# Two-layer attention kernel: in the even late steps from 24 on, the values directly behind the scores

## The diff under test

In the even late steps whose batch n-3 is turned by VectorE (24, 26, 28 and 30), TensorE's list has `values(n - 2)` directly behind `scores(n)`; before, the turns of units 2 and 3 of batch n-1 stood between them. `values(n - 2)` keeps its waits: the exponentials of its batch and the normalisation of batch n-3. The other engines' lists are the same.

```diff
             def late_step(n):
                 m, odd = divmod(n, 2)
                 scores(n)
+                front = not odd and by_dve(n - 3)
+                if front:
+
+                    values(n - 2)
                 if n > LATE and by_pe(n - 3):
                     o_back(n - 3)
                 turn(n - 1, 2)
                 turn(n - 1, 3)
-                values(n - 2)
+                if not front:
+                    values(n - 2)
                 if n == LAST:
                     turn(n, 0)
                     values(n - 1)
```

## The program it belongs to

```python
def _self_attn(x, mask, ...):            # layer 0, after _layer_norm(tgt, g1, be1)
    score = einsum('bshd,bthd->bhst', q, k) / sqrt(HD) + (1.0 - mask[:, None]) * -1e9
    p = softmax(score)
    return einsum('bhst,bthd->bshd', p, v).reshape(b, s, d) @ Wo.T + bo
tgt = tgt + _self_attn(tgt1, ...)
tgt = tgt + (memory @ Wg.T + bg)
ff = relu(_layer_norm(tgt, g2, be2) @ W1.T + b1) @ W2.T + b2
x = tgt + ff
# layer 1: query = x, key_value = ctx
attn = softmax(Q @ K.T / sqrt(8))
x = (attn @ V) @ W_o.T + b_o + query
return (x - mean) / sqrt(var + 1e-5) * gamma + beta
```

## Baseline

| | |
|---|---|
| time, median of 3 runs | 221.77 us (221.46 to 221.92) |
| the profiled execution | 221.6 us, its span 219.8 us |
| TensorE (PE) busy | 209.8 us, 95% of the span |
| VectorE (DVE) busy | 176.8 us, 80% |
| GpSimd (POOL) busy | 178.4 us, 81% |
| ScalarE (ACT) busy | 141.7 us, 64% |
| share of TensorE in the chain that ended last | 86% |

### One profiled run, no edit

How to read it: one execution, slowest core, us unless ns; L and a number is a source line. 1 busy time by engine, 2 the same in 40 slices (tenths; PEclk the granted TensorE clock), 3 DMA queues, 4 the chain that set the end, 5 groups by cost and what they waited for, 6 DMA issues and landing times.

```text
span 219.8 us, 7312 instructions
## 1 busy us (share of the span) xinstructions
PE 209.8 (95%) x2348; PEld 163.3 (74%) x2348; DVE 176.8 (80%) x1304; ACT 141.7 (64%) x310; POOL 178.4 (81%) x229
## 2 busy tenths in 40 slices
PE   7879999999999999999999999999999999999972
PEld 7547777797779877887778777987777777677851
DVE  3699999798789786895869854786779898999973
ACT  3577565975767757855666567857665658575633
POOL 7799889998899888986887768768877979797940
PEclk9999999999999999999999999999999999999997
DMA  6605063000000000000000000000000101010002
GB/s 185 199 13 157 31 210 125 4 1 27 0 15 16 0 27 3 3 24 3 25 3 0 25 3 16 13 3 28 0 28 3 48 4 48 7 47 3 3 25 95
DMA packets 7814, 8.09 MB, mean 37 GB/s; under 512 B 1632, under 2 KB 7136, under 8 KB 7776
## 3 DMA queue, kind: packets, MB, share of 16 engines
q1 hardware_dynamic: 7488, 7.35, 10.4%
q10 hardware_dynamic: 288, 0.27, 0.5%
HBM read 4.60 MB, written 1.05 MB: 26 GB/s over the span
## 4 chain that ended last, share of the span: by engine, by line
PE 86%; DVE 6%; POOL 2%; ACT 2%; issue 2%; POOLq 1%
PE S L273 15%; PE E L328 13%; PE O L299 13%; PE S L328 7%; PE D L461 7%; PE D L328 6%; PE D L401 3%; PE D L444 3%; PE D L453 3%; PE D L402 3%; DVE t_sb L936 3%; PE D L424 2%; PE O L493 1%; PE O L494 1%; PE D L421 1%
## 5 line engine op out<-in xcount | busy, mean ns | idle before, releaser
L1250 POOL TENSOR_TENSOR t_sb<-t_sb,mx 128x512 f32<-128x512 f32 x127 | 129.0, 1042 | 25.3 <-DVE t_sb L938 17.0
L938 DVE TENSOR_SCALAR_CACHE_REDUCE t_sb<-S 128x128 f32<-128x128 f32 x256 | 55.8, 286 | 14.3 <-PE S L273 14.3
L936 DVE CUSTOM_DVE_ANT_0 t_sb<-S,mb 128x128 f32<-128x128 f32 x256 | 56.1, 284 | 7.5 <-PE S L273 7.5
L698 ACT ACTIVATE p_sb<-E 128x512 f32<-128x512 f32 x64 | 38.3, 598 | 30.8 <-PE E L328 30.4
L328 PEld LDWEIGHTS E<-ident,t_sb 128*128 128x128 f32 x256 | 29.0, 141 | 17.4 <-POOL t_sb L1250 11.4
L328 PE MATMUL E<-ident,t_sb 128*128 128x128 f32 x256 | 39.7, 278 | 1.1 <-ACT q_sb L757 1.1
L273 PE MATMUL S<-kbd,q_sb 32*128 32x512 f32 x256 | 36.5, 639 | 0.5 <-ACT q_sb L757 0.4
L299 PE MATMUL O<-p_sb,v_aug 128*32 128x128 f32 x960 | 32.4, 276 | 0.4 <-ACT p_sb L698 0.4
L299 PEld LDWEIGHTS O<-p_sb,v_aug 128*32 128x32 f32 x960 | 24.4, 109 | 6.7 <-issue 3.3
L698 ACT ACTIVATE p_sb<-S 128x512 f32<-128x512 f32 x33 | 19.8, 599 | 9.4 <-PE S L328 9.4
L698 ACT ACTIVATE p_sb<-D 128x512 f32<-128x512 f32 x31 | 18.5, 596 | 6.4 <-PE D L328 6.4
(11 more groups left out here) (162 smaller groups left out, 342.1 us busy)
## 6 DMA issues: line engine op xcount, KB each, us to landing
kbd<-k_sb SPq DMA_DIRECT2D x60, 32.0 KB, 1.8
x_all<-in_x SPq DMA_DIRECT2D x8, 128.0 KB, 3.1
m_all<-in_mask SPq DMA_DIRECT2D x8, 128.0 KB, 3.9
cT<-in_ctxT SPq DMA_DIRECT2D x2, 512.0 KB, 5.9
out_dram<-y_out SPq DMA_DIRECT2D x7, 128.0 KB, 1.9
wT<-in_w SPq DMA_DIRECT2D x1, 512.0 KB, 4.8
rep<-in_rows ACTq DMA_DIRECT2D x1, 256.0 KB, 4.0
wT<-in_w SPq DMA_DIRECT2D x1, 256.0 KB, 4.6
```

Of the source, the lines that this page charges most:

```text
L698: A(p_sb[:, u % RP], turn_bank(n, r)[:], ACT.Exp).then_inc(s_exp, 1)
L936: last = V.tensor_tensor_reduce(t, s, mb[:, n % RM], 1.0, -3.4e38, ALU.add, ALU.max, top)
L938: last = V.tensor_scalar(t, s, 1.0, None, ALU.mult, ALU.max, accum_out=top)
L1250: G_.tensor_tensor(t, t, mx[:, u % RT].unsqueeze(2).to_broadcast([128, UH, S]), ALU.subtract).then_inc(s_sub, 1)
```

## A guess before measuring

TensorE was taken to bound the kernel, without slack. Instead of saving 0.15 us a step, the late copy of O makes each step 0.19 worse; four steps make 0.8 us, giving 222.6 us, range 221.3 to 223.2.

## Timing with the edit

Change in run time: +0.27%.

The changed kernel takes 222.32 us (median of 8 runs, 222.1 to 222.63), the kernel before on the same chips 221.84 us (8 runs). The ratio is 1.0027 with a 95% interval of 1.0015 to 1.0039: slower by 0.3%. By this ratio it is 0.6 us; the two medians differ by 0.48 us.

What follows compares the result with a forecast made beforehand.

Steps and rivals of the forecast that it cites:

- TensorE bounds the late steps, and every wait on it counts: Even late steps: TensorE runs without a hole, so every transition and new wait on it counts in full.
- The values in front save 0.15 us a step of TensorE's own work: Steps 24, 26, 28, 30: TensorE's own work 2.95 instead of 3.10, if values enter behind the scores as cheaply.
- But the exponentials are later, and the copy behind them is late: ScalarE, same steps: exponentials of units 2 and 3 come 1.06 later; the copy of O runs 179.56 to 179.94.
- The turn of O can't have its weights loaded ahead when its input comes late, and so takes longer as well: TensorE's turn of O, unable to preload weights, ends near 179.94 + 0.03 + 0.20 + 0.22 = 180.39, where it ended at 180.20.
- 0.19 worse a step, 0.8 in all, 222.6 us: Turn of O ends 0.19 later a step; four steps make 0.8 us, nothing gives it back; slower had chance 0.63.
- the other outcome that was given a chance: Whole kernel: time within 0.2% of the kernel before, chance 0.20.
- The normalisation ahead of the values is not late: Changed even steps: the normalisation ahead of the values ends within the scores, so this input does not delay them.

## Review

### Why the prediction was right

The main cause: in four steps, TensorE's turn of O waited for ScalarE's copy of O into SBUF, because that copy stands in ScalarE's list behind two exponentials which the change made 1.02 us later. Behind a late copy the turn of O costs 0.37 us more (0.15 idle, and 0.44 instead of 0.22 for itself), while the new order saves only 0.19 of TensorE's own work. Three of the four steps grew from 5.26 to 5.43 or 5.44 us and the last from 5.29 to 5.44, and the four together make the 0.66 us that the chain is behind at the last scores (202.97 against 202.31 us). Measured were 222.32 against 221.84 us, ratio 1.0027, which is 0.6 us. With the copy put ahead of the exponentials, and nothing else touched, the same TensorE order took 221.06 us against 221.69 on the same chips, ratio 0.9968: the late copy alone turns a gain of 0.7 us into a loss of 0.6.

Point by point:

- *TensorE bounds the late steps, and every wait on it counts.* It held. The odd steps kept their lengths (5.30 us for step 25, 5.35 for step 27, 5.34 for step 29, in both kernels), and nothing behind the loop gave time back: the last turn of the chain stands at 216.37 us where it stood at 215.71, the same 0.66 as at the last scores.
- *The values in front save 0.15 us a step of TensorE's own work.* The direction held, the size was too small. A turn directly behind the scores costs 0.59, one behind another turn 0.44. The prediction took 0.64 for the turn behind the values; it measured 0.60, and 0.59 with the early copy. The first projection, no longer behind the values, cost 0.43 where it had cost 0.63, as taken. TensorE's own work from the scores to the turn of O went from 3.10 to 2.91, 0.19 less, as the kernel with the early copy shows without any wait. The values themselves cost 1.01 both behind the turns and behind the scores, so they do not pay more for entering there.
- *But the exponentials are later, and the copy behind them is late.* The chain of causes held, with sizes that were off by some hundredths and partly cancelled. The exponentials came 1.02 later, not 1.06. From the end of the scores the copy was forecast to start 2.68 later and started 2.61 later (178.65 for the end of the turn, then 178.68, 179.17 and 179.65 for the three ScalarE instructions: a pitch of 0.49 and 0.48, not 0.50); the turn of O was forecast to end 3.51 later and ended 3.49 later (180.53 - 177.04). From the end of the copy to the end of that turn the prediction took 0.03 + 0.20 + 0.22 = 0.45, the 0.20 from no row; it measured 0.04 + 0.44 = 0.48.
- *The turn of O can't have its weights loaded ahead when its input comes late, and so takes longer as well.* It held. When its input is there, its weights are loaded while the matmul before it still runs (from 179.60 in the kernel before, for a turn that stands in the chain at 179.98 with 0.22). When it waits, they are not: it stands in the chain with 0.44, and the queue of weight loads was idle for 0.55 us ahead of it.
- *0.19 worse a step, 0.8 in all, 222.6 us.* The direction and the place were right and the size a little high: 0.17 a step in three steps, 0.15 in the last, which has other projections, 0.66 in the chain, and 222.32 us measured. At 0.3% (interval 0.15 to 0.39%) the loss lies close to the other outcome that was given a chance, no more than 0.2% off.
- *The normalisation ahead of the values is not late.* It held. In step 26 VectorE had written it at 176.22, and the scores ended at 177.04.

Where the 0.19 comes from is told by the kernel with the values between the turns of units 2 and 3 and an early copy: it has the values earlier too, but a turn behind the scores and a turn behind the values, and its step was 5.22 us against 5.07 with the values directly behind the scores; its time did not differ from the kernel before (221.5 us, ratio 0.9997, 0.9984 to 1.001). The scores are matmuls on 32 rows, the values write 32 columns each, and the turns and projections use the whole array. What costs here is to come from one of the first two forms to the whole array: 0.15 us more for a turn behind the scores, 0.15 to 0.20 us more for a turn or a projection behind the values. The values show no such price, with 1.01 us behind either. The Trainium skill has the rule in "TensorEngine Tiling (Array Packing)", section "Key Properties": changing the tiling mode drains the engine. The trace agrees in part: scores, values, turns has one change fewer than scores, turns, values and then turns or projections, and its step is 0.15 to 0.19 us shorter (5.07 against 5.22 and 5.26); the change from scores to values shows no price of its own. That it is a drain which costs the time is not shown: at each of these entries the weight loads are not ahead of the matmuls either (in step 26 of the changed kernel, those of the first turn behind the values start at 177.98, after 0.20 us of idle time, and the values end at 178.05), and no run separates the two.

Nor did TensorE go round a waiting instruction. In the changed kernel the turn of unit 0 of the new batch stands behind the turn of O and had its input while the engine idled (GpSimd made the four subtractions of that batch in 4.03 us from 178.07 on, so by an estimate the first was done at about 179.1). Put one place ahead, with the copy as late as ever, this turn filled the hole, the step fell to 5.06 us and the time to 221.2 us (ratio 0.9979). The Trainium skill says in "TensorE: Matmul & The Clock Gate", section "Step-by-step: what each phase is for", that weight loads can be pulled ahead but the matmuls stay in program order. The trace agrees, and in it no later weight load passes the one that waits either: that queue was idle for 0.55 us.

How sharply the place of the copy decides was seen where it was underrated. With the values only between the turns of units 2 and 3, the copy was expected in time and the kernel no slower; that rested on a slip in the arithmetic, which put the copy where the exponential of unit 3 starts. It took 222.82 us (ratio 1.0049), because the exponential of unit 3 started at 179.55 and the copy behind it ended at 180.42, 3.10 behind the scores. Moving the copy between the two exponentials brought the time to 221.5 us (ratio 0.9997).

### What to carry to other kernels

When a block moves forward in the list of the engine that bounds the kernel, ask what moves back, and follow it through the list of the engine that reads it: an instruction that was early can stand there behind the ones that have become late, and be needed soon. Move the reader's copy together with its producer, or give the bounding engine one ready piece of work ahead of the result that it waits for; here either turned 0.3% slower into 0.2 to 0.3% faster. The idle time in front of a copy (0.39 us here) isn't its slack when the work in front of it is what moves.

### What the runs showed of the hardware that was not expected

With the values directly behind the scores and the copy of O ahead of the exponentials (221.06 us), VectorE and GpSimd begin to bound the last step, by a tenth of a microsecond. The four changed steps of that kernel are shorter than those of the kernel before by 0.20, 0.19, 0.20 and 0.20, 0.79 us, but the measured ratio of 0.9968 is 0.71 us. In step 31 its chain goes through VectorE's maxima and GpSimd's subtraction before it comes back to TensorE:

```profile
203.62 0.09 DVE t_sb L946
...
203.78 1.05 POOL t_sb L1258
...
204.88 0.66 PE E L328 x4
```

TensorE's timeline there, first the values, then the weight loads of that turn:

```profile
203.72 1.08 PE L299 MATMUL O<-p_sb,v_aug 128*32 128x128 f32 x32
204.88 0.42 PEld L328 LDWEIGHTS E<-ident,t_sb 128*128 128x128 f32 x4 [0.34 <-POOL t_sb L1258]
```

The values had ended at 203.72 + 1.08 = 204.80, so TensorE waited some 0.08 us. That is about the difference between 0.79 and 0.71. A further gain on TensorE in these steps would first have to get past this wait; no run here tries it.
